# A coded index lookup, and a ring of five half-groups for gathered rows, in a three-lane tower kernel

### What does this kernel compute?

```python
sim = einsum('pbnhd,pkhd->pbnhk', q, pk_keys)            # p = 2, h = 8, k = 64
scores, idx = top_k(sim, 16)
index = idx[0][..., :, None] + (idx[1] * 64)[..., None, :]
score = scores[0][..., :, None] + scores[1][..., None, :]
final_scores, pk_idx = top_k(score.reshape(..., 256), 16)
final_indices = take_along_axis(index.reshape(..., 256), pk_idx, axis=-1)
weights = softmax(final_scores)
# per token and head: sum over the 16 of weights * table[final_indices]; one row is key and value, 128 floats
```

### What was edited?

The lookup of the 16 indices no longer builds a mask of equal places and multiplies it with the indices. The place, times 65536, is added to every candidate index once for all heads; for each head the wanted place times 65536 is subtracted, and a minimum of absolute values leaves the index. `cand` and `cand2` now lie in the memory of `sim`, and the ring has five halves of 8 rows. The first half of a head is summed straight into `kv_tile`; for the second, that sum is first added to its row 0, and then the 8 rows are reduced into `kv_tile`.

```diff
-        "c_iota": np.broadcast_to(np.arange(NPAIR), (P, NPAIR)),
+        "c_place": np.broadcast_to(np.arange(NPAIR) * CODE, (P, NPAIR)),
...
-        rows = sb("rows", [P, 2, 17, P])
+        rows = sb("rows", [P, HALVES, 8, P])
...
-        cand, cand2 = sb("cand", [P, PKH, NPAIR]), sb("cand2", [P, PKH, NPAIR])
+        spare = sim[:].rearrange("p g k -> p (g k)")
+        cand, cand2 = [spare[:, o:o + PKH * NPAIR].rearrange("p (h n) -> p h n", n=NPAIR) for o in (0, PKH * NPAIR)]
...
-                return rows[:, n // 4 % 2, n % 4 * 4 + k, :]
+                return rows[:, n // 2 % HALVES, n % 2 * 4 + k, :]
...
-                    if n >= 8 and n % 2 == 0:
-                        q7.wait_ge(*summed(n // 2 - 3))
+                    if n >= 2 * HALVES and n % 2 == 0:
+                        q7.wait_ge(*summed(n // 2 - HALVES + 1))
...
-                    step(nc.vector.tensor_copy(flat(fposf), flat(fpos)))
+                    step(nc.vector.tensor_scalar(flat(fposf), flat(fpos), CODE, None, ALU.mult))
+                    step(nc.vector.tensor_tensor(cidx[:], cidx[:], bc(coded_place, [P, PKH, NPAIR], 1), ALU.add))
                     yield
...
                     for h in range(PKH):
-                        step(nc.vector.tensor_tensor(hot, bc(fposf[:, h, :], [P, TOPK, NPAIR], 2),
-                                                     bc(iota, [P, TOPK, NPAIR], 1), ALU.is_equal))
-                        step(nc.vector.tensor_tensor(hot, hot, bc(cidx[:, h, :], [P, TOPK, NPAIR], 1), ALU.mult))
-                        step(nc.vector.tensor_reduce(gidf[:, h, :], hot, AX.X, ALU.add))
+                        step(nc.vector.tensor_tensor(far, bc(cidx[:, h, :], [P, TOPK, NPAIR], 1),
+                                                     bc(fposf[:, h, :], [P, TOPK, NPAIR], 2), ALU.subtract))
+                        step(nc.vector.tensor_reduce(gidf[:, h, :], far, AX.X, ALU.min, apply_absolute_value=True))
...
+                        here = rows[:, half % HALVES]
                         dve.wait_ge(*scaled(n + 1))
-                        if half:
-                            dve.wait_ge(*summed(half))
-                        if half % 2:
+                        if half % 2 == 0:
                             if h == 0 and t:
                                 dve.wait_ge(*kv_stored(16 * t))
-                            nc.vector.tensor_reduce(kv_tile[:, h, :], rows[:, half // 2 % 2, 8:17].rearrange("p k c -> p c k"),
-                                                    AX.X, ALU.add).then_inc(*summed.up())
+                            nc.vector.tensor_reduce(kv_tile[:, h, :], here.rearrange("p k c -> p c k"), AX.X, ALU.add
+                                                    ).then_inc(*summed.up())
                         else:
-                            nc.vector.tensor_reduce(rows[:, half // 2 % 2, 16, :],
-                                                    rows[:, half // 2 % 2, 0:8].rearrange("p k c -> p c k"),
-                                                    AX.X, ALU.add).then_inc(*summed.up())
+                            dve.wait_ge(*summed(half))
+                            nc.vector.tensor_tensor(here[:, 0, :], here[:, 0, :], kv_tile[:, h, :], ALU.add
+                                                    ).then_inc(*joined.up())
+                            dve.wait_ge(*joined(half // 2 + 1))
+                            nc.vector.tensor_reduce(kv_tile[:, h, :], here.rearrange("p k c -> p c k"), AX.X, ALU.add
+                                                    ).then_inc(*summed.up())
```

More of the change, by code:

```diff
@@ L38 @@
 NPAIR = _off
+CODE = 65536.0
+HALVES = 5
 def constants():
@@ L278, in build @@
         headoff = const("c_headoff", [P, PKH])
-        iota = const("c_iota", [P, NPAIR])
+        coded_place = const("c_place", [P, NPAIR])
         ownhead = const("c_ownhead", [P, 4, C])
@@ L1608, in gather_lane @@
             (tile_in, half_in, sims, shifted, exps, search_step, found, scaled, summed, kv_stored, stood, last_ix,
-             last_rows, last_in, last_out) = mid.signals(
+             last_rows, last_in, last_out, joined) = mid.signals(
                 "tile_in", "half_in", "sims", "s_shifted", "exps", "search_step", "found", "scaled", "summed",
-                "kv_stored", "stood", "last_ix", "last_rows", "last_in", "last_out")
-            landed = mid.signals(*[f"landed{s}" for s in range(8)])
+                "kv_stored", "stood", "last_ix", "last_rows", "last_in", "last_out", "joined")
+            landed = mid.signals(*[f"landed{s}" for s in range(2 * HALVES)])
             LAST = NT - 1
@@ L1692, in scalar @@
                         t, h = n // 32, n // 4 % PKH
-                        act.wait_ge(*landed[n % 8](64 * (n // 8 + 1)))
+                        act.wait_ge(*landed[n % (2 * HALVES)](64 * (n // (2 * HALVES) + 1)))
                         for k in range(4):
@@ L1712, in pool @@
                             in_offset=bass.IndirectOffsetOnAxis(ap=gidx[:, t % 2, h, n % 4 * 4 + k:n % 4 * 4 + k + 1], axis=0),
-                        ).then_inc(*landed[n % 8].up(16))
+                        ).then_inc(*landed[n % (2 * HALVES)].up(16))
                     yield 5.4
-                for s in range(8):
-                    q7.wait_ge(*landed[s](64 * GROUPS // 8))
+                for s in range(2 * HALVES):
+                    q7.wait_ge(*landed[s](64 * len(range(s, GROUPS, 2 * HALVES))))
                 q7.wait_ge(*last_ix(1))
@@ L1781, in search @@
                     step(ins)
-                    step(nc.vector.tensor_copy(flat(fposf), flat(fpos)))
+                    step(nc.vector.tensor_scalar(flat(fposf), flat(fpos), CODE, None, ALU.mult))
+                    step(nc.vector.tensor_tensor(cidx[:], cidx[:], bc(coded_place, [P, PKH, NPAIR], 1), ALU.add))
                     yield
-                    hot = sim2[:].rearrange("p g k -> p (g k)")[:, 0:TOPK * NPAIR].rearrange("p (k n) -> p k n", n=NPAIR)
+                    far = sim2[:].rearrange("p g k -> p (g k)")[:, 0:TOPK * NPAIR].rearrange("p (k n) -> p k n", n=NPAIR)
                     for h in range(PKH):
-                        step(nc.vector.tensor_tensor(hot, bc(fposf[:, h, :], [P, TOPK, NPAIR], 2),
-                                                     bc(iota, [P, TOPK, NPAIR], 1), ALU.is_equal))
-                        step(nc.vector.tensor_tensor(hot, hot, bc(cidx[:, h, :], [P, TOPK, NPAIR], 1), ALU.mult))
-                        step(nc.vector.tensor_reduce(gidf[:, h, :], hot, AX.X, ALU.add))
+                        step(nc.vector.tensor_tensor(far, bc(cidx[:, h, :], [P, TOPK, NPAIR], 1),
+                                                     bc(fposf[:, h, :], [P, TOPK, NPAIR], 2), ALU.subtract))
+                        step(nc.vector.tensor_reduce(gidf[:, h, :], far, AX.X, ALU.min, apply_absolute_value=True))
                         yield
```

### What did one profiled run look like?

How to read it: one execution, slowest core, us unless ns; L and a number is a source line. 1 busy time by engine, 2 the same in 40 slices (tenths; PEclk the granted TensorE clock), 3 DMA queues, 4 the chain that set the end, 5 groups by cost and what they waited for, 6 DMA issues and landing times. The chain is left out here.

```text
span 14324.7 us, 127441 instructions
## 1 busy us (share of the span) xinstructions
PE 9013.3 (63%) x33792; PEld 5752.2 (40%) x33792; DVE 8973.5 (63%) x27112; ACT 5477.8 (38%) x12847; POOL 8160.7 (57%) x8204
## 2 busy tenths in 40 slices
PE   5754456676657666676667766676666766443376
PEld 3432223453435433454334433454334444332254
DVE  2266664667756676667856676666756677666623
ACT  1123332445434443444434443344424444333321
POOL 0037774677547673677636774577736776577700
PEclk6575556555765567555765557555675557555566
DMA  0012222222122212222122222122122221222210
GB/s 17 3 41 56 60 54 62 62 66 62 43 64 68 66 49 52 62 68 63 48 57 64 64 60 59 49 68 67 50 56 59 67 64 40 70 72 67 55 37 9
DMA packets 839532, 787.77 MB, mean 55 GB/s; under 512 B 627218, under 2 KB 672115, under 8 KB 838724
## 3 DMA queue, kind: packets, MB, share of 16 engines
q0 software_dynamic: 262400, 537.92, 14.3%
q1 hardware_dynamic: 576358, 241.20, 7.1%
HBM read 688.05 MB, written 90.49 MB: 54 GB/s over the span
## 5 line engine op out<-in xcount | busy, mean ns | idle before, releaser
L1710 POOL DMA_INDIRECT rows<-in_k_table,gidx x8192 | 8153.0, 995 | 5428.9 <-issue 2423.6
L1695 ACT ACTIVATE rows<-rows,wnow 128x128 f32<-128x128 f32 x8192 | 2575.5, 389 | 1569.3 <-DMA rows<-in_k_table,gidx 1555.1
L725 PE MATMUL psum<-kT,qT 64*128 64x512 f32 (+11 forms) x2880 | 1649.4, 835 | 743.9 <-DVE part_max L827 664.7
L827 DVE CUSTOM_DVE_ANT_0 probs<-psum,strip 128x512 f32<-128x512 f32 (+5 forms) x1440 | 755.1, 543 | 1704.1 <-PE psum L725 1696.0
L738 PE MATMUL psum<-sb_c_ident,probs 128*128 128x128 f32 (+2 forms) x4320 | 1072.0, 381 | 626.6 <-ACT turned_probs L797 395.5
L797 ACT COPY turned_probs<-psum 128x512 f32<-128x512 f32 (+3 forms) x1152 | 545.3, 473 | 2066.5 <-PE psum L738 2064.8
L1828 DVE TENSOR_REDUCE kv_tile<-rows 128x128 f32<-128x1152 f32 x512 | 1080.9, 2111 | 313.3 <-ACT rows L1695 173.0
L738 PEld LDWEIGHTS psum<-sb_c_ident,probs 128*128 128x128 f32 (+2 forms) x4320 | 685.9, 208 | 1428.9 <-issue 999.0
L1831 DVE TENSOR_REDUCE rows<-rows 128x128 f32<-128x1024 f32 x512 | 969.2, 1893 | 273.0 <-ACT rows L1695 147.3
L752 PE MATMUL psum<-v_h,turned_probs 128*128 128x65 f32 x4608 | 977.2, 375 | 126.7 <-DVE y_h L857 125.5
L752 PEld LDWEIGHTS psum<-v_h,turned_probs 128*128 128x128 f32 x4608 | 961.1, 301 | 153.3 <-issue 127.4
(11 more groups left out here) (447 smaller groups left out, 14519.7 us busy)
## 6 DMA issues: line engine op xcount, KB each, us to landing
rows<-in_k_table,gidx POOLq DMA_INDIRECT x8192, 2.5
dram_kv<-kv_tile SPq DMA_DIRECT2D x64, 512.0 KB
q_h<-dram_q SPq DMA_DIRECT2D x128, 256.0 KB
k_h<-dram_kv SPq DMA_DIRECT2D x128, 256.0 KB
dram_qpk<-qpkT SPq DMA_DIRECT2D x32, 576.0 KB
qt<-dram_qpk SPq DMA_DIRECT2D x72, 256.0 KB
dram_y<-y_h SPq DMA_DIRECT2D x64, 288.0 KB
y_all<-dram_y SPq DMA_DIRECT2D x8, 2304.0 KB, 11.0
```

Source lines behind the costliest of these rows:

```text
L725: nc.tensor.matmul(psum[0:rows, r:r + b - a], qT[part, tile(t)], kT[part, a:b], start=True, stop=True).then_inc(*scored.up())
L827: nc.vector.tensor_tensor_reduce(hb.probs[p % 2][0:rows, a:b], psum[0:rows, r:r + b - a], mask, 1.0, LOWEST, ALU.add, ALU.max, accum_out=h ...
L1695: ins = nc.scalar.activation(row(n, k), row(n, k), ACT.Copy, scale=wnow[:, t % 2, h, n % 4 * 4 + k:n % 4 * 4 + k + 1])
L1710: nc.gpsimd.indirect_dma_start(out=row(n, k), out_offset=None, in_=io["k_table"], in_offset=bass.IndirectOffsetOnAxis(ap=gidx[:, t % 2, h, ...
```

### How long did it take before?

| what | value |
|---|---|
| median of three | 14341.17 us |
| profiled execution, its own time | 14326.5 us |
| its span | 14324.7 us |
| PE, DVE, ACT, POOL busy | 63%, 63%, 38%, 57% |
| granted TensorE clock, mean | 0.599 of full |
| DVE busy late in one pass in 5200 to 5500 us | 70.78, 88.72 and 79.65 us of each 100 |
| one pass: first gather, last gather of rows, copies behind the barrier | 4075.30, 5528.35, 5608.99 us |

### What was predicted before the run?

GpSimd's gathers and VectorE's late sums were taken to bound passes in turn; 59 us from first searches, 225 from fewer waits and 15 from shorter gathers made about 300 us less: 14040 us, range 13820 to 14230.

### What happened to the run time?

New time over old: 0.9748, so faster.

The changed kernel takes 13989.3 us (13959.39 to 13992.24, three runs) against 14341.17 us: 0.9748 of the time before, 95% interval 0.9726 to 0.977, or 352 us less.

A forecast was written before the change was run, and what follows sets the result against it.

The forecast's parts named there:

- Little of VectorE's relief is on the path by itself; the rest works through the ring.: Of some 516 us less VectorE work, only 59 us counts directly; a fifth half gives GpSimd about 10 us more room.
- 450 of the 813 us of waits go, and half of that reaches the end.: GpSimd's waits for VectorE's sums shrink by 450 us; front and back lanes let 225 us reach the end.
- The first search: Before each pass's first gather, the search GpSimd waits for ends about 7.4 us earlier, 59 us over eight passes.
- The gathers' stretching: GpSimd's gathers, 995 ns against a 944 ns median, are stretched less, for 15 us more gain.
- The sums: On VectorE, a 128-element addition per head adds 128 us (0.25 us each); the shorter second reduction gives back 112 us.
- The coding of 400 elements: Added VectorE work in each search, about half of 0.986 us each, 36 us for 72 searches.
- The way to a slower kernel: In the lookup, the minimum runs at half the sum's speed, costing another 568 us: about 14400 us; chance of slower 0.04.

### Why the forecast of the total was right, and most of its steps were wrong

**The main cause.** The kernel became 352 us faster because the coded lookup takes one of three passes over 800 elements for each head away from VectorE, and because in the six passes that carry three lanes VectorE's time is on the path. With the coded lookup and a ring of the old size the kernel took 14020.8 us; with the old lookup in its place, all else the same, 14384.7 us: 364 us for 528 us of VectorE's busy time. The ring of five halves is worth 28 us with the old lookup and about 32 with the coded one, and the new way of summing, with `cand` in the memory of `sim`, costs 41 us. Together, 41 - 364 - 32 = -355 us, next to the measured -352; the sum has to come out, since the steps lead from one kernel to the other.

**The total was forecast at 14040 us, 301 us less; 13989.3 was measured.** The direction held and the size was within a sixth. The two parts of the change were not told apart rightly, and that the sum came out so near is luck in part.

**"Little of VectorE's relief is on the path by itself; the rest works through the ring."** This step failed. The forecast took VectorE's relief of 516 us (the trace gives 489.5) as worth 59 us at the first search of a pass, and gave most of the gain, 225 of its 300 us, to fewer waits of GpSimd, by room and relief together. The fifth half with the old lookup left the kernel at 14356.5 us, and 733 of the 813 us of waits remained. Where the new sums and four halves stood alone the waits were 836 us; from there the fifth half took away 103 us of waits and 28 us of time, the coded lookup 376 us of waits and 364 us of time. GpSimd's waits for sums are for the most part a symptom: they say how far VectorE has fallen behind in its program, and more room mostly lets GpSimd end earlier and wait longer at the barrier. With the old lookup, the fifth half moved the last gather of a middle pass from 78.4 to 91.8 us before the copies behind the barrier.

**"450 of the 813 us of waits go, and half of that reaches the end."** The waits fell by 457 us, as forecast, but not by the cause named; and the half that was let through was no rule of the kernel. It was argued from the front and back lanes, which end some 80 us behind the last gather and were taken as a bound of their own. They share VectorE and got shorter too: in the three-lane passes that end grew only from about 80 to between 92 and 94 us, while the passes lost 59 us. Seen from GpSimd, the waits for sums fell by 457 us, the gathers' busy time rose by 37, the pauses between them by 30 and the waits for a search by 28, and so its last gather began 361 us earlier (13604.9 and 13243.8 us). So the fall in waits and the gain of 352 us are the same event, counted on another engine.

**The first search.** It was priced at 7.4 us in each of eight passes, 59 in all, and this held nearly: the first gather came 7.6 us earlier in each of the two-lane passes, and 3.3 to 8.1 us earlier in the three-lane ones (3.3 in the pass from 3960.18 us, where it stood 115.1 us behind the copies, and 111.8 after), 52 us in all. The waits for a search, 2191 us, came out at 2219 all the same, since they also hold the end of the pass before, which grew. In the two-lane passes, where gathers run back to back, not all of the 7.6 us reached the end: the gathers of these passes were busy for 2.5 and 4.4 us longer, and the passes were 4.0 and 3.2 us shorter.

**The gathers' stretching.** A gather takes 944 ns in the median and 995 in the mean, and the forecast let 15 us of the difference go with the removed passes. It grew by 37 us. VectorE's work in general was taken for the cause; the runs show that the kind matters, and that one subtraction costs the gathers as much as the mask and the product before it (last section).

**The sums.** The joining addition was estimated at 0.25 us and took 0.29; 512 of them and the shorter second reductions added 39 us of VectorE's time in place of the 16 that the forecast charged, and the new sums cost 41 us of the end. The coding of 400 elements took 576 ns, not half of 0.986 us. These two are small.

**The way to a slower kernel** was a minimum of absolute values at half the speed of a sum. It took 986 ns, exactly the sum's time.

**Where VectorE's time counts.** At 63% busy over the whole run VectorE does not look like a limit. The average holds passes of different kinds. The two passes with two lanes had 61 us of VectorE's work removed from each and gained 4 and 3 us: there GpSimd sets the pace, with waits for sums under 3 us in all in each. The six with three lanes had 61 us removed as well and gained 59 us each, 0.96 us for each microsecond. A part of that may be TensorE's clock: the same 4222 matmuls of a three-lane pass were busy for 1110 us before and 1096 after in the mean, and the granted clock of the passes was 0.61 of full before and 0.61 to 0.62 after. Whether these 14 us are a cause of the shorter pass or follow from it was not separated. The place within such a pass matters less than was supposed: 556 us of reductions that nothing reads, put between the searches of the changed kernel where VectorE was busy about half of the time, cost 251 us: 42 us in a three-lane pass, 0.6 us for each microsecond, and nothing in the first two-lane pass. Over the whole kernel that is 0.45 us per microsecond, where work in the lookup is worth 0.7 (364 us for 528). Why is not settled; the removed pass and the added one differ in kind as well as in place. Nor does the rate of the first pass hold for more: with the two passes of the new lookup left out as well, another 1054 us of VectorE's work, the kernel took 13517.9 us, again 0.45 us per microsecond. How much of the cost goes through matrix products that wait for VectorE, and how much through the sums, was not separated either.

### What carries over to other kernels?

When lanes are merged into one program order on each engine, cost a change pass by pass and by how many lanes share the engine there, not by the engine's average: here a microsecond taken from VectorE gave back nearly one in three-lane passes and 0.06 in two-lane ones. A producer that waits for ring places waits for its consumer. Before the ring is made deeper, look what ends the stage: if the consumer's engine is late there too, most of the room only moves the wait to the barrier, as here 80 of 103 us. Where a change has two parts, run each alone: this total was forecast well by adding the wrong parts.

### What did the runs show of the hardware?

GpSimd's indirect gathers are slowed by some of VectorE's instructions and not by others of the same length. Put at the same places of the changed kernel, 576 masks (two inputs in SBUF, 800 elements, 989 ns each) left the gathers at 8350.6 us and 576 reductions (982 ns) at 8178.4, 172 us apart or 0.3 us for each mask, and the kernels' times 66 us apart. The traces show it gather by gather. With the masks, 259 gathers began while one of the 576 ran and took 1458 ns in the mean; with the reductions, 445 began while one ran and took 944 ns, the median of all. The 259 alone make 133 of the 172 us. A pair of masks and the gathers beside it, in order of time (start, us):

```profile
1067.56 1.51 POOL L1713 DMA_INDIRECT rows<-in_k_table,gidx  x1 [0.30 <-issue]
1068.29 2.02 DVE L1811 TENSOR_TENSOR sim<-fposf,sb_c_place 128x800 f32<-128x800 f32 x2
1069.38 1.75 POOL L1713 DMA_INDIRECT rows<-in_k_table,gidx  x1 [0.30 <-issue]
1071.43 0.94 POOL L1713 DMA_INDIRECT rows<-in_k_table,gidx  x1 [0.30 <-issue]
```

and a pair of reductions:

```profile
1066.83 2.01 DVE L1811 TENSOR_REDUCE fposf<-sim 128x16 f32<-128x800 f32 x2
1067.03 0.94 POOL L1713 DMA_INDIRECT rows<-in_k_table,gidx  x1 [0.30 <-issue]
1068.28 0.94 POOL L1713 DMA_INDIRECT rows<-in_k_table,gidx  x1 [0.30 <-issue]
```

The change took a pass with two inputs away, and the gathers still did not get shorter: nearly as many of them were caught by one such pass as by two in a row. Before, 387 gathers began during a mask of the lookup (1390 ns in the mean) and 57 during a product (1586 ns), 210 us over 944 ns in all; after, 415 began during a subtraction (1493 ns), 228 us over. That is half of the 37 us by which the gathers' time grew.

The Trainium skill, in "SBUF — State Buffer", section "Who interferes with whom", says that a reduction never contends with GpSimd on trn2; the 944 ns of the gathers beside reductions agree. For an operation on two tensors in SBUF it names contention with GpSimd's reads, and infers that the making of descriptors is not hindered. The gathers here, whose indices lie in SBUF, were hindered: 1458 ns beside masks.

The last pass, in which nothing was changed, took 24 us longer in the profile after than in the one before (718.8 and 694.9 us); in the profiles of the other six kernels it took 709.7 to 720.7 us, so the one before is the odd one. It ran the same 2117 matmuls. Before and after (us, then busy us and instructions of PE, PEld, DVE, ACT and POOL, the granted clock, DMA share and GB/s):

```profile
13630.00:14324.00 694.00, 494.32 (x2117) 334.19 (x2117) 194.10 (x559) 166.22 (x273) 0.00 (x0) 0.62 0.11 23
```

```profile
13269.00:13987.00 718.00, 526.46 (x2117) 354.59 (x2117) 194.00 (x559) 166.38 (x273) 0.00 (x0) 0.58 0.10 22
```

TensorE's granted clock was 0.62 of full in one and 0.58 in the other, and its busy time 494 and 526 us. A difference of 20 us between two profiles can come from there, so the parts of this change that are worth 30 to 40 us are judged by repeated times.
